# Decoder kernel: who splits the weights of the first self attention, and when the router weights are split

**Profile.** How to read it: one execution, slowest core, us unless ns; L and a number is a source line. 1 busy time by engine, 2 the same in 40 slices (tenths; PEclk the granted TensorE clock), 3 DMA queues, 4 the chain that set the end, 5 groups by cost and what they waited for, 6 DMA issues and landing times.

```text
span 790.3 us, 9213 instructions; the slowest of 8 cores (771.3 to 790.3 us)
## 1 busy us (share of the span) xinstructions
PE 680.5 (86%) x3151; PEld 480.2 (61%) x3151; DVE 527.2 (67%) x822; ACT 338.3 (43%) x531; POOL 197.5 (25%) x145
## 2 busy tenths in 40 slices
PE   7968899999999896979999999505859994979998
PEld 3855455488888665657777776404724472868676
DVE  6784145556457776569989998466736459785484
ACT  1022246731215142457777776410224403756382
POOL 5732023121252216000034430060071006151000
PEclk8988579999999898989999999855976997999999
DMA  6477359320130335899999998560582433740642
GB/s 192 122 228 190 101 147 291 114 80 27 55 110 25 132 85 188 261 307 336 345 312 327 331 323 277 179 183 0 132 220 102 98 62 107 178 142 2 218 179 70
DMA packets 53038, 133.89 MB, mean 169 GB/s; under 512 B 6992, under 2 KB 26960, under 8 KB 43392
## 3 DMA queue, kind: packets, MB, share of 16 engines
q1 hardware_dynamic: 46528, 103.15, 43.5%
q0 software_dynamic: 4304, 26.22, 10.0%
q10 hardware_dynamic: 2160, 3.93, 1.3%
HBM read 112.41 MB, written 19.66 MB: 167 GB/s over the span
## 4 chain that ended last, share of the span: by engine, by line
PE 61%; DVE 12%; issue 10%; DMA 8%; POOL 5%; ACT 2%; SPq 2%; POOLq 0%; DVEq 0%; ACTq 0%
PE PSUM L443 34%; PE PSUM L460 5%; PE PSUM L762 5%; DMA RAW<-weights_in 3%; PE PSUM L725 2%; PE PSUM L750 2%; PE PSUM L2079 2%; POOL f_rows_in L1386 2%; PE PSUM L1468 1%; PE PSUM L2306 1%; DMA f_rows_out<-PB 1%; POOL QS L1396 1%; DMA QS<-MR 1%; DVE WR L418 1%; DVE XT L470 1%
## 5 line engine op out<-in xcount | busy, mean ns | idle before, releaser
L443 PE MATMUL PSUM<-WR,XT 128*128 128x512 f32 (+1 forms) x744 | 180.2, 394 | 7.3 <-DVE XT L470 6.4
L443 PEld LDWEIGHTS PSUM<-WR,XT 128*128 128x128 f32 x744 | 135.9, 192 | 39.4 <-issue 12.5
L432 POOL TENSOR_TENSOR WR<-RAW,WR 128x2048 fp32r<-128x2048 f32 (+1 forms) x21 | 71.4, 3410 | 79.3 <-DVE WR L418 78.9
L443 PE MATMUL PSUM<-WR,SRC 128*128 128x512 f32 x336 | 84.6, 406 | 3.7 <-DVE XT L470 2.9
L460 PE MATMUL PSUM<-ident,PB 128*128 128x128 f32 x300 | 48.5, 298 | 41.0 <-DVE PB L517 28.8
L443 PEld LDWEIGHTS PSUM<-WR,SRC 128*128 128x128 f32 x336 | 63.8, 195 | 18.1 <-issue 5.2
L460 PEld LDWEIGHTS PSUM<-ident,PB 128*128 128x128 f32 x300 | 35.7, 150 | 53.4 <-DVE PB L517 30.2
L807 DVE TENSOR_REDUCE nmx<-PSUM 128x1 f32<-128x384 f32 (+3 forms) x48 | 28.2, 600 | 49.3 <-PE PSUM L727 49.1
L465 ACT ACTIVATE XT<-PSUM 128x512 fp32r<-128x512 f32 x49 | 27.8, 597 | 64.6 <-PE PSUM L460 64.1
L443 PE MATMUL PSUM<-XT,WR 128*128 128x512 f32 x168 | 42.0, 412 | 4.7 <-issue 4.7
L762 PE MATMUL PSUM<-PB,VB 128*64 128x512 f32 (+3 forms) x128 | 44.3, 516 | 0.0
(11 more groups left out here) (289 smaller groups left out, 1279.6 us busy)
## 6 DMA issues: line engine op xcount, KB each, us to landing
RAW<-weights_in SPq DMA_DIRECT2D x36, 1024.0 KB, 7.8
Q<-weights_in SPq DMA_DIRECT2D x6, 1024.0 KB
CT<-ctxT_in SPq DMA_DIRECT2D x17, 256.0 KB, 4.2
AO<-weights_in SPq DMA_DIRECT2D x4, 1024.0 KB, 8.1
ROW<-weights_in SPq DMA_DIRECT2D x4, 1024.0 KB
f_rows_in<-idle_rows SPq DMA_DIRECT2D x2, 1920.0 KB, 10.5
QS<-f_rows_in SPq DMA_DIRECT2D x15, 256.0 KB, 9.5
f_rows_out<-PB ACTq DMA_DIRECT2D x15, 256.0 KB, 7.7
```

The lines of the kernel that those rows point to most:

```text
L432: eng.tensor_tensor(dst, raw_place(chunk)[1][:, :, cols], hi, ALU.subtract).then_inc(*split_mark(lo_sem(chunk), chunk, part))
L443: ins = pe.matmul(dst, lhs(l, kb), rhs(r, kb), start=first and kb == 0 and n == 0, stop=last and kb == blocks - 1 and n == 2)
```

**Old kernel.**

| quantity | value |
|---|---|
| median of 3 runs | 788.03 us (787.64 to 790.34) |
| profiled execution, its own time | 792.08 us |
| span of the slowest core in it (core 1) | 790.3 us |
| spans of the eight cores | 771.3 to 790.3 us |
| granted TensorE clock of the eight cores | 0.908 to 0.929 |
| TensorE busy | 680.5 us (86%) |
| VectorE busy | 527.2 us (67%) |
| ScalarE busy | 338.3 us (43%) |
| GpSimd busy | 197.5 us (25%) |
| chain that ended last, by engine | PE 61%, DVE 12%, issue 10%, DMA 8%, POOL 5% |

**Computes.**

```python
def _L0_attn_ref(x, wq, wk, wv, wo):      # x is the layer norm of the input
    ...
    q = (x @ wq).reshape(B, S, H, D)      # B 2, S 512, H 16, D 32
    k = (x @ wk).reshape(B, S, H, D)
    v = (x @ wv).reshape(B, S, H, D)
    q = apply_rope(q)                     # x1*cos - x2*sin, x1*sin + x2*cos
    k = apply_rope(k)
    scores = jnp.einsum('bqhd,bkhd->bhqk', q, k) / math.sqrt(D)
    ...
    attn = jax.nn.softmax(scores + causal, axis=-1)
    out = jnp.einsum('bhqk,bkhd->bqhd', attn, v).reshape(B, S, E)
    return out @ wo
...
x = x + _L0_attn_ref(_layernorm(x), ...)      # then cross attention, routed FFN
...                                           # and a second layer of the same three
```

**Modification.** The hi copies of the q and k weights, in 128-column parts, go from VectorE to ScalarE, where the first two stand between the hi evictions of the transposed tiles. The hi copy of the value weights goes to ScalarE, behind the hi of the second rotated product; their lo part goes from GpSimd to VectorE, behind the rotary work of the first k pair. The split of the router weights goes from the middle of the rotary work to the end of VectorE's part of the first self attention. The semaphores follow the engines.

```diff
--- before.py
+++ after.py
@@ -337,12 +337,12 @@
 
 
         ON_POOL = ("A1o0", "A1o1", "X1o", "F1h0", "F1h1", "F1h2", "F1d0")
-        ON_SCALAR = ("X1k", "X1v", "X1ki", "A1kv", "A1q0", "A1q1")
+        ON_SCALAR = ("A0v", "X1k", "X1v", "X1ki", "A1kv", "A1q0", "A1q1")
 
         def hi_sem(chunk):
             if chunk in ON_POOL:
                 return "w_hi_p"
-            return "w_hi_a" if chunk.startswith(("F0", "F1")) or chunk in ON_SCALAR else "w_hi"
+            return "w_hi_a" if chunk.startswith(("F0", "F1")) or chunk in ON_SCALAR + ("A0q", "A0k") else "w_hi"
 
         def when_hi(chunk):
             return when(hi_sem(chunk), chunk)
@@ -418,12 +418,13 @@
             eng.tensor_copy(slot_view(chunk)[:, 0, 0:n, cols], src[:, :, cols]).then_inc(
                 *split_mark(hi_sem(chunk), chunk, part))
 
-        def split_hi_act(act, chunk):
+        def split_hi_act(act, chunk, part=None):
+            n, cols = blocks_of(chunk), columns(part)
             act.wait_ge(*when(raw_sem(chunk), chunk))
             if slot_free(chunk):
                 act.wait_ge(*filled(slot_free(chunk)))
-            act.activation(slot_view(chunk)[:, 0, 0:blocks_of(chunk)], raw_place(chunk)[1], ACT.Copy).then_inc(
-                *split_mark(hi_sem(chunk), chunk, None))
+            act.activation(slot_view(chunk)[:, 0, 0:n, cols], raw_place(chunk)[1][:, :, cols], ACT.Copy).then_inc(
+                *split_mark(hi_sem(chunk), chunk, part))
 
         def split_lo(eng, chunk, part=None, hi_whole=False):
             n, cols = blocks_of(chunk), columns(part)
@@ -619,9 +620,8 @@
                     v.tensor_tensor(rope(n, s_), bank(key), sin, ALU.mult).then_inc(*frees(key))
                 if n:
                     lo(n - 1)
-                if n == 0:
-                    split_hi(v, "A0v")
-                    router_split(v)
+                if n == 1:
+                    split_lo(v, "A0v")
             lo(len(PAIRS0) - 1)
 
             v.memset(V0[:, :, :, 32:64], 1.0).then_inc(*mark("v0_ones", 0))
@@ -635,8 +635,6 @@
                     pool.wait_ge(*when("src_lo", 2 * (n - 2) + 1))
                 pool.tensor_tensor(rope(n, 6), rope(n, 2), rope(n, 3), ALU.subtract).then_inc(*mark("rope_sum", 2 * n))
                 pool.tensor_tensor(rope(n, 7), rope(n, 4), rope(n, 5), ALU.add).then_inc(*mark("rope_sum", 2 * n + 1))
-                if n == 0:
-                    split_lo(pool, "A0v")
 
         def a0_qkv_act(act):
             for n in range(len(SRC0)):
@@ -645,6 +643,8 @@
 
                     act.wait_ge(*when(f"src_stored{n % 4}", n - 4))
                 act.activation(SRC[:, n % 4, 0, :], rope(n // 2, 6 + n % 2), ACT.Copy).then_inc(*mark("rope_hi", n))
+                if n == 1:
+                    split_hi_act(act, "A0v")
             act.wait_ge(*when("v0_ones", 0))
             for t in range(NT - 1):
                 a0_act_v(act, t)
@@ -2606,17 +2606,12 @@
                 ln_stats(v, "A0", t)
                 if t:
                     ln_xn(v, "A0", t - 1, range(NT))
-            parts = [(f"A0{T}", m) for T, m in SRC0]
-            split_hi(v, *parts[0])
             ln_xn(v, "A0", NT - 1, range(NT))
-            ln_lo(v, "A0", 0)
-            split_hi(v, *parts[1])
-            for t in range(1, NT):
+            for t in range(NT):
                 ln_lo(v, "A0", t)
-            for part in parts[2:]:
-                split_hi(v, *part)
             a0_qkv_dve(v)
             a0_dve(v)
+            router_split(v)
             f0_dve_tables(v)
             x0_dve(v)
             f0_dve(v)
@@ -2627,8 +2622,13 @@
         @block.scalar
         def _(act):
             act.wait_ge(*when("small_in", 0))
+            parts = [(f"A0{T}", m) for T, m in SRC0]
             for t in range(NT):
                 ln_hi(act, "A0", t)
+                if t < 2:
+                    split_hi_act(act, *parts[t])
+            for part in parts[2:]:
+                split_hi_act(act, *part)
             a0_qkv_act(act)
             a0_act(act)
             x0_act(act)
```

**Forecast.** It took VectorE's late rotary work to hold up a chain mostly TensorE afterwards: 6.9 + 1.7 + 1.5 = about 10 us, against 0.5 to 1 us for the router, so 9.3 us gained: 778.7 us, range 775.0 to 784.5 us.

**After the run.** Change in run time: -0.7%.

The change made the kernel faster: the ratio of after to before is 0.993 with a 95% interval of 0.9907 to 0.9954, which is 5.5 us of 788.03 us (3.6 to 7.3 us). Put on the 788.03 us of the page before, that is 782.5 us. The median of all executions was 785.92 us beside 788.94 us for the kernel before in the same series; the ratio leaves out executions in which one die ran longer at a lower granted clock, or which took over 1.5% more than the fastest.

What follows compares the result with a forecast made beforehand.

Steps and rivals of the forecast that it cites:

- Rotary work 6.9 us sooner: First self attention: the rotary half on the sixth product runs near 33.7 us instead of 40.65 us, 6.9 us sooner.
- The value weights' lo part: On VectorE in the first self attention: about 2 us, done before the sixth product is full.
- The transfers keep their prices: Store and stack transfers behind the rotary work cost the same; last stack lands near 47.6 us instead of 54.5 us.
- The clock stays at 2.4 GHz, worth 1.7 + 1.5 us: TensorE at the first maxima: fourth value product 2.84 instead of 4.57 us, eight maxima about 2 us less (1.5 in sum).
- The router split costs 0.5 to 1 us at the end of the attention: VectorE's router split, now at the end of the first self attention, takes 0.5 to 1 us off the gain.
- Nearly all of it reaches the end: Gain at the head of a mostly TensorE chain reaches the end nearly whole: 9.3 us.
- The other side that the prediction named: Strongest rival: transfers or lower clock cut the advance to about 5 us, router stalls 4.6 us; 787.6 us, no separate chance.

**Why the prediction was right, and where its terms were off.**

The forecast was 778.7 us, in a range of 775.0 to 784.5 us. The ratio of 0.993 puts the kernel at 782.5 us: 5.5 us gained where 9.3 us were forecast.

**The main cause.** The change is worth 5.5 us (ratio 0.993, 0.9907 to 0.9954). It comes from VectorE catching up with TensorE in the front of the attention. Before, GpSimd made the lo part of the value weights in one 4.60 us operation, and VectorE's router subtractions beside it took 4.62 us for two 128x32 tiles; the rotary work on the sixth product then ran at 40.65 us though its input was full at about 34 us. The GpSimd operation before, on core 1:

```profile
30.08 4.60 POOL L432 TENSOR_TENSOR WR<-RAW,WR 128x2048 fp32r<-128x2048 f32 x1 [2.59 <-DVE WR L418]
```

The evidence is in four partial kernels, read at the rotary work on the sixth product as the mean of the eight cores. With the value weights alone moved and the router left in its place, the subtractions took 1.37 us and the rotary work came 3.9 us sooner. With the router alone moved, the stall passed to the next VectorE operations with two SBUF inputs (4.61 us instead of 2.38 us for two) and the rotary work came 3.2 us sooner. With everything but the router moved it came 4.8 us sooner, with the whole change 5.0 us. The hi copies of the q and k weights on ScalarE gave 1.8 us alone, since VectorE then still waited 4.1 us for the value weights and stalled for 4.60 us behind them. What these kernels show is the lead inside the program; their ratios, 0.993 to 0.998, do not tell the parts apart.

The Trainium skill, GPSIMD Engine Reference, section 1 Specifications, says that GpSimd shares its SBUF interfaces with VectorE and contends with VectorE instructions that have two SBUF inputs or run in a 2-port mode. The traces agree: with the router alone moved, beside the 4.60 us operation the products with one PSUM input kept 0.68 us, and the first operation with two SBUF inputs took 2.92 us instead of 0.68 us, ending 0.5 us after GpSimd's.

**"Rotary work 6.9 us sooner": too large, 5.0 us.** The prediction had VectorE ready for the sixth product when it was full. The value weights' lo part was put at about 2 us; on VectorE, begun while one of GpSimd's 1.74 us sums still had 1.2 us to run, it took 3.38 us and ended at 34.6 us. The prediction also left out that the fifth product, too, had then still to be rotated. So the work on the sixth began at 35.73 us on core 1 and not at 33.7 us. The sums of the rotary work themselves are what the lo part collided with. A side remark, not tried here: the lo parts of the first k pair, on which the first stack waits, stand behind the rotary work of the third pair in VectorE's order, though their input was there at 33.1 us; they began at 36.9 us.

**"The transfers keep their prices": right.** On core 1 the store to DRAM took 2.76 us (2.98 us before), the last wait for the stack read back from it 4.20 us (4.32 us). The first maxima began 5.8 us sooner as the mean of eight cores; from the rotary work on the sixth product to them it was 12.7 us (13.4 us before).

**"The clock stays at 2.4 GHz, worth 1.7 + 1.5 us": wrong in this kernel, about 0.5 us.** TensorE's wait ahead of the maxima shrank from 5 to 9 us to 1.1 to 2.1 us, but not to nothing, and the clock fell to 1.2 GHz near 50 us in all eight cores. The fourth value product took 4.77 us on core 1 where 2.84 us was forecast, so nothing came of the 1.7 us. The maxima ahead of it took 3.2 us instead of 4.1 us in the mean, 0.9 us of the 1.5 us, as part of them still ran at 2.4 GHz. (The prediction's text says about 2 us for them; its own ratio, applied to 4.1 us, gives the 1.5 us of its sum.) The lead grew only from 5.8 us at the maxima to 6.3 us at their turn, TensorE's transpose of them behind the fourth value product. With eight matmuls of zeros put into the wait no core lost the clock there and the product took 2.98 us, but the whole change with only the router split put back in its old place, in the same series, kept it without them in seven of eight cores, so how much of this term can be had is open.

**"The router split costs 0.5 to 1 us at the end of the attention": it cost nothing that shows.** The two subtractions took 1.37 us there, and nothing is recorded as waiting for them. ScalarE's first exponential behind them had 0.8 us less of a lead in every core, but the lead of TensorE's products over the same core's record before is the same on both sides of that place, within 0.05 us.

**"Nearly all of it reaches the end": agrees, but is not shown.** The lead at the turn of the first maxima is 6.3 us, and 5.5 us (3.6 to 7.3 us) reached the time. The other kernels do not bear it out as clearly. With the value weights alone moved the lead at the turn was 5.6 us and the time fell by 1.3 us (between 4.8 us less and 2.2 us more); with the whole change and the matmuls of zeros it was 8.0 us and the time fell by 3.4 us (between 7.3 us less and 0.6 us more). The whole change measured once more gave 3.6 us (between 7.6 us less and 0.3 us more). So the forecast of 9.3 us was off by the first and the third term above, rotary work and clock, and how much of a lead is kept is known only to some microseconds. The direction was right, and the sum was about 1.7 times too large.

**The other side that the prediction named (an advance of about 5 us and a router stall of 4.6 us, 787.6 us).** The advance did come out near 5 us, but not because transfers or a lower clock took it back: it was 5.0 us already in the rotary work. The router stall did not come back: 1.37 us beside a 1.29 us GpSimd operation.

**Why one profile shows 12.5 us.** From the turn of the first maxima to the first context product (the first product of the cross attention), 83 to 96 us before, the granted clock falls to 1.2 GHz at places that differ by core, for 0 to 31 us before and 3 to 17 us after. Over 60 core records of eight profiles (low time up to 51 us) the length of that part is 82.3 us + 0.46 us for every microsecond at the low clock (correlation 0.98). Busy time by stretch, before, core 6 and core 1:

```profile
60.00:110.00 50.00, 45.20 (x235) 24.03 (x233) 25.04 (x47) 22.76 (x43) 10.31 (x3) 1.00 0.74 198
```

```profile
60.00:110.00 50.00, 44.88 (x164) 23.08 (x162) 15.65 (x31) 14.26 (x27) 9.03 (x2) 0.67 0.52 127
```

The same kernel in the same 50 us: at clock 1.00 it recorded 235 matmuls, at 0.67 164, TensorE being busy equally long. After, core 1 had this:

```profile
60.00:110.00 50.00, 47.03 (x202) 23.81 (x202) 22.88 (x42) 21.10 (x40) 10.31 (x3) 0.83 0.65 168
```

On core 1 that part took 96.4 us, 30.7 us of them at the low clock, before, and 89.5 us with 17.1 us after: 6.9 us of the 12.5 us, on top of the 6.3 us at the turn, with 0.7 us lost again behind it. The mean low time in that part was 14.9 us per core before and 9.4 us after; at 0.46 that is 2.5 us, and the mean lead does grow from 6.3 to 8.7 us over it. Whether this is the change's doing is open. The whole change with the router split put back had 17.9 us of low time and the one with the matmuls of zeros 17.5 us, which speaks against it; the whole change once more had 6.8 us in its cores 0 to 3. The time is that of the slowest of eight cores. Over the same records the length of this part goes with a core's span at a correlation of 0.83, while all that lies behind it took 625 to 635 us. That fits with partial kernels that have a clear lead in the trace and yet give ratios from 0.993 to 0.998 with intervals that overlap.

**What to carry to other kernels.**

- Before placing an operation beside another engine, look at how long that engine's operation is: here two 128x32 subtractions with two SBUF inputs on VectorE waited for the whole of a 4.60 us GpSimd operation. Cut the long one, give it to another engine, or put work with a PSUM operand beside it.
- A gain at the head of a chain is a lead that can be read at a point of the program on every core. Where the clock wanders from core to core, compare such points and not the spans.
- A wait that shrinks has not gone. With waits of 0.5 to 2 us the clock fell in 17 of 27 core records, and with less it stayed in 10 of 10, all of them in profiles with a stretch at 0.8. Count on the clock's return only where TensorE does not wait.

**What was not expected of the hardware.**

- Two subtractions of 128x32 took 4.62 us beside a 4.60 us GpSimd operation, and 1.37 us beside the 1.3 us sums, so in both cases their time is that of the neighbour.
- A wait of TensorE of 1.1 to 2.1 us, after more than 30 us at 2.4 GHz, was followed by 1.2 GHz in all eight cores of the changed kernel's profile; when the same kernel was profiled once more, one core with a wait of 1.1 us kept 2.4 GHz.
- The clock in the attention stage differs between cores that run the same instructions at the same time, by up to 51 us at the low level in one core and none in another of the same execution (with the router split alone moved), which spread the length of that part from 81.3 to 105.8 us.
